# Experts of a mixture layer: w1's blocks as the stationary operand, with its weights laid out by pair and partition

## The edit

`mm1` takes w1's 128 x 128 blocks (128 inputs d, 128 of the 512 inner units) as the stationary operand and streams the 64 columns of `xt` of one expert: eight matmuls in place of two, whose result has inner units on partitions. `ht` and `h_copy` go; `bias1` reads `mm1`'s result directly and stands one step earlier on VectorE. The host hands w1 and w2 over reordered, so that one pair's weights are one contiguous block with one row of 4 KB per partition, where before a partition read two rows of 2 KB, one from each expert.

```diff
-                e.dma_start(w1s[b], w1v[bass.ds(RING * r + s, 1)].rearrange("o d a h -> (o d) a h"))\
+                e.dma_start(wbuf[b][:, 0:1024], w1[bass.ds(RING * r + s, 1)].rearrange("o d w -> (o d) w"))\
                     .then_inc(loaded, 16)
...
-                e.dma_start(wbuf[b][:, 1024:2048].rearrange("p (a h) -> p a h", a=2),
-                            w2v[bass.ds(RING * r + s, 1)].rearrange("o p a h -> (o p) a h")).then_inc(loaded, 16)
+                e.dma_start(wbuf[b][:, 1024:2048], w2[bass.ds(RING * r + s, 1)].rearrange("o p w -> (o p) w"))\
+                    .then_inc(loaded, 16)
...
                 if later(j):
-                    e.wait_ge(*S.at("hs", j - 1))
-                for a in range(2):
-                    last = nc.tensor.matmul(ps[a * CAP:(a + 1) * CAP, 1 + s % 2, :], xt[s % 2][:, a * CAP:(a + 1) * CAP],
-                                            w1s[b][:, a, :], start=True, stop=True)
-                last.then_inc(S("h_psum"), 1)
-
-            def ht(j, s, r):
-
-                e.wait_ge(*S.at("hs", j + 1))
-                if later(j):
                     e.wait_ge(*S.at("hb", j - 1))
                 for c in range(HC):
-                    last = nc.tensor.transpose(ps[:, 3 + s % 2, c * P:(c + 1) * P],
-                                               hs[s % 2].rearrange("n (p c) -> n c p", c=HC)[:, c, :], ident[:, :])
-                last.then_inc(S("ht_psum"), 1)
+                    for a in range(2):
+                        last = nc.tensor.matmul(ps[:, 3 + s % 2, c * P + a * CAP:c * P + (a + 1) * CAP],
+                                                w1s[b][:, a, c, :], xt[s % 2][:, a * CAP:(a + 1) * CAP],
+                                                start=True, stop=True)
+                last.then_inc(S("h_psum"), 1)
...
-            pipeline(e, RING, ROUNDS, [(3, t_in), (2, mm1), (1, ht), (0, mm2)])
+            pipeline(e, RING, ROUNDS, [(3, t_in), (2, mm1), (0, mm2)])
...
-            pipeline(e, RING, ROUNDS, [(2, h_copy), (1, bias1), (0, y_copy)])
+            pipeline(e, RING, ROUNDS, [(2, bias1), (0, y_copy)])
...
+        if name == 'L0_ffn_w1':
+            a = _np.asarray(a).reshape(2, PAIRS, D, H // HC, HC).transpose(1, 2, 0, 4, 3).reshape(PAIRS, D, 2 * H)
+        if name == 'L0_ffn_w2':
+            a = _np.asarray(a).reshape(2, PAIRS, P, HC, D).transpose(1, 2, 0, 3, 4).reshape(PAIRS, P, 2 * HC * D)
```

More of the change, by code:

```diff
@@ L96 @@
                   prefix=4, picked=7, W=K, place=K, halves=1, gathered_codes=3, code=1, decode=8, xn_stored=16,
-                  zeroed=16 * K, x_psum=PAIRS, xt=PAIRS, h_psum=PAIRS, hs=PAIRS, ht_psum=PAIRS, hb=PAIRS,
+                  zeroed=16 * K, x_psum=PAIRS, xt=PAIRS, h_psum=PAIRS, hb=PAIRS,
                   hT=PAIRS, y_psum=PAIRS, yo=PAIRS, gdiag=K * NI, sum=8, x=8, x4=0)
@@ L176, in macaron @@
         wbuf += [R1[:, 2048:4096], state_more[:, :, :].rearrange("p u n -> p (u n)")]
-        w1s = [w[:, 0:1024].rearrange("p (a h) -> p a h", a=2) for w in wbuf]
+        w1s = [w[:, 0:1024].rearrange("p (a c h) -> p a c h", a=2, c=HC) for w in wbuf]
         w2s = [w[:, 1024:2048].rearrange("p (a c d) -> p a c d", a=2, c=HC) for w in wbuf]
@@ L190, in macaron @@
         picked = BIG[:, B1:B1 + 3072].bitcast(BF).rearrange("p (k e i) -> p k e i", k=K, i=NI)
-        hs = [BIG[:, B1 + 512 * u:B1 + 512 * u + 512] for u in range(2)]
         hb = [BIG[:, B1 + 1024 + 512 * u:B1 + 1536 + 512 * u] for u in range(2)]
@@ L233, in macaron @@
         LST = [ln_sems.again(n, STAT_TOTALS) for n in range(2)]
-        w1v = w1.rearrange("(a j) d h -> j d a h", a=2)
         b2v = b2_dram.rearrange("w (a j) d -> j w a d", a=2)
-        w2v = w2.rearrange("(a j) (p c) d -> j p a (c d)", a=2, c=HC)
         def inverse_root(e, S, i0, i1, n):
@@ L551, in moe_tensor @@
             mm1(1, 1, 0)
-            ht(0, 0, 0)
-            pipeline(e, RING, ROUNDS, [(3, t_in), (2, mm1), (1, ht), (0, mm2)])
+            pipeline(e, RING, ROUNDS, [(3, t_in), (2, mm1), (0, mm2)])
             if f == 1:
@@ L675, in later, with bias1 @@
                 return not (type(j) is int and j < 2)
-            def h_copy(j, s, r):
+            def bias1(j, s, r):
                 e.wait_ge(*S.at("h_psum", j + 1))
[L679 to L684, removed]
                 if later(j):
@@ L696, in y_copy @@
                 nc.vector.tensor_copy(yo[s], ps[:, 5 + s % 2, 0:D]).then_inc(S("yo"), 1)
-            h_copy(0, 0, 0)
-            h_copy(1, 1, 0)
             bias1(0, 0, 0)
-            pipeline(e, RING, ROUNDS, [(2, h_copy), (1, bias1), (0, y_copy)])
+            bias1(1, 1, 0)
+            pipeline(e, RING, ROUNDS, [(2, bias1), (0, y_copy)])
         def moe_sum(e, S, g):
@@ L1504 @@
     for name in _INS:
-        a = _np.ascontiguousarray(inputs[name])
+        a = inputs[name]
+        if name == 'L0_ffn_w1':
+            a = _np.asarray(a).reshape(2, PAIRS, D, H // HC, HC).transpose(1, 2, 0, 4, 3).reshape(PAIRS, D, 2 * H)
+        if name == 'L0_ffn_w2':
+            a = _np.asarray(a).reshape(2, PAIRS, P, HC, D).transpose(1, 2, 0, 3, 4).reshape(PAIRS, P, 2 * HC * D)
+        a = _np.ascontiguousarray(a)
         arrays[f"in_{name}"] = a
```

## The computation

```python
D = 128; H = 512; E = 64; K = 3; C = 64
buf = jnp.zeros((E, C, D), x.dtype).at[fe, pos].set(xf[tok], mode='drop')
h = jax.nn.gelu(jnp.einsum('ecd,edh->ech', buf, w1) + b1[:, None, :], approximate=False)
y = jnp.einsum('ech,ehd->ecd', h, w2) + b2[:, None, :]
rows = y[fe, jnp.minimum(pos, C - 1)] * (fg * valid.astype(x.dtype))[:, None]
out = jnp.zeros_like(xf).at[tok].add(rows)
```

## Baseline

| what | value |
|---|---|
| median of 3 runs | 812.74 us (811.37 to 814.8) |
| profiled execution, its own time | 810.88 us |
| span of that execution | 809.2 us |
| PE, PEld busy | 676.6 us (84%), 415.4 us (51%) |
| DVE, ACT, POOL busy | 609.9, 443.4, 493.6 us |
| mean granted TensorE clock | 0.927 of full speed |
| chain of waits, shares of the span | PE 57%, DVE 17%, POOL 10%, DMA 4% |
| loads of expert weights | 120 of 512 KB, 5.7 us from issue to landing |
| DMA in 100 to 110 us (first loop) | share 1.01, 344 GB/s |
| DMA in 740 to 750 us (second loop) | share 0.84, 255 GB/s |
| one pair of the loop, `mm1` to the next `mm1` (132.56 to 135.70 us) | 3.14 us |

### One profiled run, no edit

One profiled execution on the slowest core, in us unless ns is written; L12 is line 12 of the kernel. 1 busy time (PEld: TensorE's weight loads), 2 busy tenths in 40 slices (PEclk: granted clock), 3 DMA queues, 4 the chain that ended last, 5 costly groups with the idle time before them and its releaser, 6 DMA issues.

```text
span 809.2 us, 27836 instructions
## 1 busy us (share of the span) xinstructions
PE 676.6 (84%) x11768; PEld 415.4 (51%) x11768; DVE 609.9 (75%) x1041; ACT 443.4 (55%) x925; POOL 493.6 (61%) x309
## 2 busy tenths in 40 slices
PE   6538999978876979899897989989969538999957
PEld 3524556557643446454554645455534424655547
DVE  7984555527679999999999999989978893555525
ACT  2302555525678869978797986966631202454520
POOL 3005666420358898988989898999981005666520
PEclk8869999989979999999999999999985859999979
DMA  8997998444534541434444144442005914998537
GB/s 278 395 322 231 374 368 288 161 131 197 140 74 107 135 106 41 119 85 135 107 117 112 26 131 99 135 106 56 4 3 192 396 37 134 378 374 279 169 121 311
DMA packets 86086, 141.08 MB, mean 174 GB/s; under 512 B 8339, under 2 KB 33565, under 8 KB 84688
## 3 DMA queue, kind: packets, MB, share of 16 engines
q1 hardware_dynamic: 81552, 126.99, 50.6%
q0 software_dynamic: 4416, 12.39, 4.2%
HBM read 112.02 MB, written 27.57 MB: 173 GB/s over the span
## 4 chain that ended last, share of the span: by engine, by line
PE 57%; DVE 17%; POOL 10%; issue 6%; ACT 4%; DMA 4%; SPq 1%; POOLq 0%; DVEq 0%; ACTq 0%
PE ps L894 10%; POOL BIG L1314 9%; PE ps L516 8%; PE ps L542 8%; PE ps L526 5%; DVE BIG L1252 5%; PE ps L916 4%; PE ps L930 4%; PE ps L569 3%; PE ps L506 2%; PE ps L838 2%; PE ps L829 2%; PE ps L484 2%; DMA BIG<-y_dram 2%; POOL BIG L1327 1%
## 5 line engine op out<-in xcount | busy, mean ns | idle before, releaser
L1314 POOL TENSOR_TENSOR BIG<-BIG,R 128x1024 f32<-128x1024 f32 x128 | 307.1, 2424 | 30.1 <-DVE BIG L1252 29.6
L1252 DVE TENSOR_TENSOR_SCAN BIG<-BIG,ps 128x1024 f32<-128x1024 f32 x128 | 286.4, 2271 | 14.8 <-PE ps L894 7.6
L894 PE MATMUL ps<-BIG,stack 64*32 64x128 f32 x8192 | 151.4, 277 | 31.3 <-DVE BIG L1252 29.2
L894 PEld LDWEIGHTS ps<-BIG,stack 64*32 64x32 f32 x8192 | 116.2, 106 | 106.0 <-DVE BIG L1252 79.8
L739 POOL DMA_INDIRECT R<-xn_dram,tok_idx x64 | 65.2, 1018 | 90.4 <-DVE row_idx L672 70.6
L753 POOL DMA_INDIRECT y_dram<-BIG,row_idx x64 | 64.6, 1010 | 63.5 <-DVE BIG L696 56.0
L681 DVE COPY BIG<-ps 128x512 f32<-128x512 f32 x64 | 44.3, 692 | 69.3 <-PE ps L516 68.3
L388 ACT ACTIVATE BIG<-BIG 128x512 f32<-128x512 f32 x64 | 40.4, 631 | 97.1 <-DVE BIG L688 94.8
L1127 ACT ACTIVATE BIG<-R,An 128x510 f32<-128x510 f32 x128 | 84.1, 709 | 5.6 <-DVE BIG L1252 5.5
L1127 ACT ACTIVATE BIG<-BIG,An 128x510 f32<-128x510 f32 x128 | 83.6, 709 | 0.2
L916 PE MATMUL ps<-BIG,fold 128*32 128x512 f32 x512 | 70.6, 626 | 13.1 <-POOL BIG L1314 13.1
(11 more groups left out here) (170 smaller groups left out, 1011.2 us busy)
## 6 DMA issues: line engine op xcount, KB each, us to landing
BIG<-in_L_ffn_w SPq DMA_DIRECT2D x120, 512.0 KB, 5.7
BIG<-y_dram SPq DMA_DIRECT2D x18, 512.0 KB, 9.5
BIG<-dt_dram SPq DMA_DIRECT2D x32, 256.0 KB, 4.8
R<-c_dram SPq DMA_DIRECT2D x32, 256.0 KB, 7.3
R<-dt_dram SPq DMA_DIRECT2D x32, 256.0 KB, 5.1
y_dram<-zeros SPq DMA_DIRECT2D x3, 2048.0 KB, 16.2
y_dram<-zeros SPq DMA_DIRECT2D x6, 1024.0 KB, 8.2
xn_dram<-R POOLq DMA_DIRECT2D x2, 2048.0 KB, 11.6
```

Source lines behind the costliest of these rows:

```text
L894: last = nc.tensor.matmul(ps[CW * slot:CW * slot + CW, 2 * (st % 2) + b, :] .rearrange("p (g s k) -> p k g s", g=2, k=4)[:, k], dT[q % 2][ ...
L1252: nc.vector.tensor_tensor_scan(state[st % 3], dA[:, st % 6].rearrange("p b g t -> p (b g t)"), ps[:, u:u + 2, :].rearrange("p b n -> p (b ...
L1314: nc.gpsimd.tensor_tensor(prod[st % RP], state[st % 3].rearrange("p (b g t) -> p b g t", b=2, g=2), Cf[q % 2][:, 2 * gp:2 * gp + 2].rearra ...
```

## Measured

Run time went up by 1.2%.

The kernel after takes 821.09 us (median of 10 runs, 817.22 to 826.6) against 811.34 us (median of 10 runs, 807.5 to 814.8): ratio 1.0124, 95% interval 1.0091 to 1.0156, some 10 us slower. Its profiled execution took 823.31 us, with a span of 821.6 us and a mean granted clock of 0.916.

A forecast was written before the change was run, and what follows sets the result against it. The prediction took TensorE to bound both expert loops: 1.69 us a pair goes, sixteen records come, 0.05 us more a pair, about 3.2 us over 64 pairs, less a few tenths at most at the loops' ends. Forecast 815.5 us, range 808 to 822.

The forecast's parts named there:

- TensorE bounds the expert loops: In both expert loops TensorE was taken as busy throughout at full clock, so a pair costs its instructions one after the other.
- what VectorE and the transfers gain is off the path: In the expert loops, VectorE losing the copy of h and the transfers' longer rows were claimed to change nothing that ends last.
- The sum for the loops: Per pair in the expert loops, TensorE instructions removed against those added: 0.05 us more, about 3.2 us over 64 pairs.
- 1.69 us of old instructions: Per pair on TensorE, the old first product, 1.01 us, and the four transposes behind it, 0.68 us, go.
- sixteen records: The new first product on TensorE: eight float32 matmuls per pair, expected to take 1.73 to 1.81 us.
- both readings from the router's logits: Sixteen records of the same shape in the router's logits took 1.81 and 1.73 us, used to price the new first product.
- the 0.05: Extra us per pair in the expert loops, taken from a span of 0.04 to 0.12 us.
- the silent one at the end of the sum: For the whole kernel: 64 pairs make about 3.2 us more, with only a few tenths given back at the loops' ends.
- The feared way to the other side: In the expert loops, sixteen records in 1.60 us would save about 5.8 us, giving about 807 us; faster by over 0.5%: 0.14.
- one hand-over less: Per pair on TensorE, the old 1.69 us hold two hand-overs, into and out of the transposes; the new sequence only one.

## Looking back

### Why the prediction had the direction right and the size at a third

The prediction said 815.5 us, 3.2 us slower, with TensorE's sequence in the expert loops as the only thing that counts; the kernel came out some 10 us slower, at 821.09 us.

The main cause of the measured time is a thing that the prediction didn't have: the length of TensorE's program. Eight matmuls in place of two and four transposes make the code ahead of the scan layer 362 instructions longer. TensorE's instructions arrive in packets of 256, and the boundaries between packets moved by 106 places in the scan layer (the layer between the two mixtures, of which no line was changed), into blocks of matmuls that feed the scan. TensorE's waits there that nothing else in the profile ended grew from 3.4 to 11.8 us, and the layer from 371.4 to 381.2 us. Put into the kernel before alone, 106 unused instructions made it slower by 0.79% (0.53 to 1.06), some 6.4 us; 256 of them, one whole packet, changed nothing (ratio 0.9984). Put into the kernel after, 150, which make the shift two whole packets, brought it from 1.0124 of the time before to 1.0031 (0.03% to 0.59% slower).

That TensorE bounds the expert loops, and that what VectorE and the transfers gain is off the path, was right, though GpSimd, told of as busy for about half, had 6.48 of 10 us. TensorE is busy for all of the loop after the change too, VectorE's busy time fell from about 5 to 3 us in 10 with no gain, and the new layout of the weights alone took 811.04 us against 812.75 (ratio 0.9985, 0.9955 to 1.0015).

The sum for the loops was: 1.69 us of old instructions go, sixteen records of 1.73 to 1.81 us come, so a pair costs 0.05 us more and 64 pairs 3.2 us. Its outcome was right, in part by luck. The sixteen records took 1.83 us, over both readings from the router's logits, which have the same shape, and not near the lower of them, as the 0.05 assumed; 1.83 - 1.69 alone is 0.14 us a pair. But they begin 0.10 us sooner after the transpose of the gathered rows, which the sum did not have, and a pair takes 3.19 us in place of 3.14. In the profiles the two loops together are 1.9 us longer, and 2.9 us with the boundaries put back. With the boundaries put back the kernel was some 2.5 us slower than before (ratio 1.0031, 1.0003 to 1.0059), which agrees with 3.2 us but is too wide to confirm it. The two parts, 6.4 us from the boundaries and 2.5 us from the rest, add up to 8.9 of the 10 us; by their intervals they are 4.3 to 8.6 and 0.2 to 4.8 us.

The step that failed is the silent one at the end of the sum: 64 pairs make 3.2 us more, and nothing else changes. It took the untouched stages to keep their times; the scan layer, untouched, grew by 9.8 us in the profile. The range up to 822 us held the 821.09 us, but no term of the sum stood behind that edge: that was luck.

The feared way to the other side, sixteen records in 1.60 us with one hand-over less, did not come: they took 1.83 us. Its 807 us lay outside the stated range of 808 to 822 us.

### What to carry to other kernels

Split a result by stages first, and look at the stages that were not touched: where one of them moved, ask what it shares with the edit. Here that was the instruction stream. In a long unrolled stretch on one engine, waits that nothing in the profile ended ("issue") in the middle of a block of like instructions, at places that agree modulo 256 in the program, were in this kernel boundaries of instruction packets. Padding by the wanted shift, with a whole packet as the control, told them from the change itself: 106 instructions cost 0.79%, 256 cost nothing. Where two versions differ in code length, and in time by about a per cent as here, such padding is worth a run before the difference is put down to the edit.

### What the runs showed of the hardware that was not expected

Waiting for instructions is not small change. In this section L875 is the line of the product that feeds the scan in the kernel after, L894 the same line in the kernel before. The longest single wait in the kernel after was 2.71 us, in a block of 64 matmuls broken after 43; in the kernel before with 106 unused instructions put in, it was 2.53 us at the same matmul. The timelines of PE, first of the kernel after, then of that padded one:

```profile
547.43 0.89 PE L875 MATMUL ps<-BIG,stack 64*32 64x128 f32 x43
551.02 1.07 PE L875 MATMUL ps<-BIG,stack 64*32 64x128 f32 x21 [2.71 <-issue]
```

```profile
544.15 0.89 PE L894 MATMUL ps<-BIG,stack 64*32 64x128 f32 x43
547.57 0.63 PE L894 MATMUL ps<-BIG,stack 64*32 64x128 f32 x21 [2.53 <-issue]
```

The clock made it worse. Busy time by engine, clock, DMA share and GB/s of the kernel after around this wait:

```profile
543.00:550.00 7.00, 4.07 (x131) 1.84 (x124) 5.20 (x3) 5.66 (x13) 7.00 (x4) 1.00 0.96 209
550.40:557.00 6.60, 5.98 (x79) 4.30 (x84) 2.29 (x1) 0.01 (x1) 5.53 (x3) 0.50 0.01 4
557.20:564.00 6.80, 6.80 (x200) 4.41 (x192) 5.49 (x3) 4.30 (x5) 3.22 (x2) 1.00 0.01 2
```

The granted clock fell from 1.00, 2.4 GHz, to 0.50, 1.2 GHz, as TensorE stood idle, and stayed there for some 6 us of dense work, in which the 21 matmuls behind the wait took 1.07 us against 0.63; the same wait in the padded kernel came with a mean clock of 0.76 over 546 to 553 us. The transfers were at their fullest just before, with a share of 0.96. The packet itself was not slow: it took 1.34 us, where those of the scan layer took 0.88 to 1.42. But it began only at 548.42 us, as TensorE stopped at 548.31; whether the transfers held it back was not tried. In the nine waits of over 0.25 us after the change, 2.20 to 2.83 us passed from the packet's start to the first matmul behind the wait.

The Trainium skill, in "Runtime: NRT & Kernel Launch", section "Instruction fetch mechanics", says that instructions are refilled in 16 KiB blocks of 256 and that the cost of crossing a boundary is "mostly hidden". The trace agrees with the block, 90 packets of 16,384 bytes for 23,076 instructions. Most crossings are hidden here too: 67 packets landed between 240 and 600 us after the change, and nine showed a wait of over 0.25 us. But these nine summed to 11.8 us, and the measurement decides. When the next packet is asked for, and so which crossings show, stays open. Nor does a visible one always cost its length. After the wait of 1.81 us that ends at 431.34 us after the change, TensorE had less to wait for the scan: over the four blocks behind it 0.65 us, where before the change it was 1.80, 0.31 and 1.03 us. From the start of the broken block to that of the fourth behind it took 13.64 us, and 13.06 before, so that 0.58 us of the 1.81 were left.
